# Mixture of experts: the down projection in three fp32r products, gates applied to the gelu outputs on GpSimd, all experts summed in PSUM

**Profile.** How to read it: one execution, slowest core, us unless ns; L and a number is a source line. 1 busy time by engine, 2 the same in 40 slices (tenths; PEclk the granted TensorE clock), 3 DMA queues, 4 the chain that set the end, 5 groups by cost and what they waited for, 6 DMA issues and landing times. The chain is left out here.

```text
span 1576.2 us, 30662 instructions
## 1 busy us (share of the span) xinstructions
PE 1351.2 (86%) x10938; PEld 1039.9 (66%) x10938; DVE 851.8 (54%) x2133; ACT 665.2 (42%) x1380; POOL 300.2 (19%) x291
## 2 busy tenths in 40 slices
PE   3759368756799999589999999999999996899997
PEld 1634335426699999356666666666666665799996
DVE  5553758764633333556666666666666655533333
ACT  2324324341344444145555555555555554344443
POOL 0006344100211111132222222222222201011110
PEclk9869669778699999689999999999999998999999
DMA  4000000000000000000000000000000000000001
GB/s 131 0 1 0 1 1 2 1 0 1 14 21 20 20 20 20 7 6 1 6 3 5 2 5 2 5 2 5 2 5 2 1 3 14 9 26 20 20 20 34
DMA packets 14126, 18.10 MB, mean 11 GB/s; under 512 B 2032, under 2 KB 8560, under 8 KB 13936
## 3 DMA queue, kind: packets, MB, share of 16 engines
q1 hardware_dynamic: 14064, 17.27, 3.7%
HBM read 16.22 MB, written 1.05 MB: 11 GB/s over the span
## 5 line engine op out<-in xcount | busy, mean ns | idle before, releaser
L1092 ACT ACTIVATE layer_prob<-layer_score,layer_neg_max 128x1024 f32<-128x1024 f32 (+7 forms) x256 | 189.0, 741 | 278.1 <-DVE layer_neg_max L1152 160.2
L1360 ACT ACTIVATE layer_hidden<-layer_up,layer_weights 128x512 f32<-128x512 f32 x272 | 185.7, 687 | 242.5 <-PE layer_up L1299 242.1
L1442 DVE SCALAR_TENSOR_TENSOR layer_acc<-layer_down,layer_gates,layer_acc 128x128 f32<-128x128 f32 x512 | 144.3, 345 | 257.8 <-PE layer_down L1305 257.8
L1305 PEld LDWEIGHTS layer_down<-layer_weights,layer_hidden 128*128 128x128 f32 x2176 | 266.6, 193 | 19.5 <-issue 8.9
L1305 PE MATMUL layer_down<-layer_weights,layer_hidden 128*128 128x128 f32 x2176 | 267.8, 277 | 8.1 <-DVE layer_acc L1427 8.1
L1001 PE MATMUL layer_turned<-ident,layer_prob 128*128 128x128 f32 x1152 | 177.1, 281 | 19.4 <-ACT layer_probT L1074 18.5
L1069 DVE COPY layer_probT<-layer_turned 128x384 f32<-128x384 f32 (+1 forms) x192 | 93.4, 487 | 158.4 <-PE layer_turned L1001 157.3
L1001 PEld LDWEIGHTS layer_turned<-ident,layer_prob 128*128 128x128 f32 x1152 | 125.5, 141 | 81.0 <-issue 34.1
L938 POOL TENSOR_TENSOR layer_by_sin<-layer_by_sin,rope 128x512 f32<-128x512 f32 x64 | 81.4, 1271 | 467.3 <-DVE layer_by_sin L1136 467.3
L1019 PE MATMUL layer_out<-layer_probT,layer_v 128*64 128x128 f32 x2304 | 154.0, 278 | 12.1 <-ACT layer_probT L1074 7.7
L982 PE MATMUL layer_score<-layer_k,layer_q 64*128 64x512 f32 (+3 forms) x768 | 160.7, 523 | 2.0 <-ACT layer_prob L1092 2.0
(11 more groups left out here) (190 smaller groups left out, 1876.6 us busy)
## 6 DMA issues: line engine op xcount, KB each, us to landing
layer_weights<-in_experts SPq DMA_DIRECT2D x34, 257.0 KB, 2.7
rope<-in_rope SPq DMA_DIRECT2D x1, 2048.0 KB, 8.6
layer_w_in<-in_attn_in SPq DMA_DIRECT2D x8, 128.0 KB, 2.1
out<-x SPq DMA_DIRECT2D x1, 1024.0 KB, 5.1
layer_w_in<-in_attn_in SPq DMA_DIRECT2D x8, 64.0 KB, 1.8
layer_w_out<-in_attn_out SPq DMA_DIRECT2D x8, 64.0 KB, 1.7
maa_w<-in_maa_w SPq DMA_DIRECT2D x1, 320.0 KB, 7.8
mix_w<-in_mix_w SPq DMA_DIRECT2D x1, 320.0 KB, 7.8
```

The source lines that it names most:

```text
L1092: act.activation(prob[:, n % NPROB, head, 0:P * (i + 1)], score[:, at:at + P * (i + 1)], ACT.Exp, bias=neg_max[:, n, head:head + 1], accum ...
L1305: mm = pe.matmul(down[:, k % 2, P * j:P * j + P], hidden[:, k % 2, m, P * j:P * j + P], weights[:, parity, W2 + P * m:W2 + P * m + P], sta ...
L1360: act.activation(hidden[:, k % 2, m, :], up[:, k % 2, m, :], ACT.Gelu, bias=weights[:, parity, m:m + 1]).then_inc(gelu_done, 1)
L1442: add = dve.scalar_tensor_tensor(out=acc[:, t, :], in0=down[:, k % 2, P * j:P * j + P], scalar=gates[:, bass.ds(i * 2 + (1 + c // NC), 1), t],
```

**Old kernel.**

| what | value |
|---|---|
| time of the profiled execution | 1577.93 us |
| its span | 1576.2 us |
| TensorE busy | 1351.2 us (86%) |
| VectorE busy | 851.8 us (54%) |
| ScalarE busy | 665.2 us (42%) |
| GpSimd busy | 300.2 us (19%) |
| stretch 1400 to 1450 us, in the second layer of experts: busy time of TensorE, VectorE, ScalarE, GpSimd | 50.00, 18.03, 21.99, 5.52 us |
| granted TensorE clock there, as a share of full speed | 1.00 |

**Task.**

```python
def _expert_stack(x, W1, b1, W2, b2):
    h = jax.nn.gelu(jnp.einsum('btd,edf->ebtf', x, W1) + b1[:, None, None, :], approximate=False)
    return jnp.einsum('ebtf,efd->ebtd', h, W2) + b2[:, None, None, :]
shared_enc = _expert_stack(x, sW1, sb1, sW2, sb2).sum(0)
weights = jax.nn.softmax(x @ gW + gb, axis=-1)
topv, topi = jax.lax.top_k(weights, TOP_K)
gated = (jax.nn.one_hot(topi, E_ROUTER, dtype=weights.dtype) * topv[..., None]).sum(axis=-2)
router_out = _expert_stack(x, rW1, rb1, rW2, rb2)
router_enc = jnp.einsum('ebtd,bte->btd', router_out, gated)
return shared_enc + router_enc + x
...
x = x + 0.5 * _L1_ffn_ref(_layernorm(x, axis=-1), ...)
```

**Modification.** W2 becomes the stationary operand of the down projection too, and the hidden values move: three fp32r products of 512 columns for each unit (a unit is one half of the hidden width of one chunk, 8 units an expert). The result has the width on the partitions and the tokens along the columns, so a gate can no longer be a number for each partition: the gate rows are written to DRAM and loaded back spread over all partitions, and GpSimd multiplies the gelu output of each unit of a routed expert by them. The gated hidden values are then rounded to a high part (ScalarE for even units, VectorE for odd ones) and VectorE subtracts it to get the low part. All experts and the bias are summed in four PSUM banks over the whole layer; at the end ScalarE copies the sum out, TensorE transposes it, and VectorE adds it to x. VectorE now splits W1 and W2 of the next expert, and does the gate comparisons between the units of the first two experts, which need no gate.

```diff
+    W1, W2 = 0, F
     ROW = 2 + 2 * F
+    UNITS = 2 * NC
+    HI_LAG, LO_LAG, DOWN_LAG = 2, 2, 5
+    RING, WIDE = 4, 8
+    TURN_AT = 12
+    UNROLLED = 3
+    COMPARISONS = [(e, later) for e in range(R) for later in (False, True) if (e < R - 1 if later else e > 0)]
+    PAIRS = (E - UNROLLED - 2) // 2
...
-        weights = sb("weights", [P, 2, ROW])
-        w_hi, w_lo = sb("w_hi", [P, 2, F], F32R), sb("w_lo", [P, 2, F], F32R)
-        zeros = sb("zeros", [P, F])
+        raw = sb("raw", [P, 2, ROW])
+        w_hi, w_lo = sb("w_hi", [P, 2, 2 * F], F32R), sb("w_lo", [P, 2, 2 * F], F32R)
         n_hi, n_lo = sb("n_hi", [P, NC, 512], F32R), sb("n_lo", [P, NC, 512], F32R)
-        hidden = sb("hidden", [P, 2, 2, 512])
-        acc = sb("acc", [P, NT, D])
+        h, gated = sb("h", [P, RING, 512]), sb("gated", [P, RING, 512])
+        h_hi, h_lo = sb("h_hi", [P, WIDE, 512], F32R), sb("h_lo", [P, WIDE, 512], F32R)
+        gate = sb("gate", [P, 2, NT * P])
...
+        gate_rows = nc.dram_tensor(f"{tag}_gate_rows", [E, NT * P], F32).ap()
+        up = ps("up", [P, RING, 512])
+        acc = ps("acc", [P, NC, 512])
...
+        def by_dve(u):
+
+            return u % 2 == 1
...
+            def load_g(e, parity):
+                sp.dma_start(gate[:, parity, :], gate_rows[bass.ds(e, 1), :].rearrange("a t -> (a t)").partition_broadcast(P))\
+                  .then_inc(g_loaded[parity], 16)
...
+            sp.wait_ge(turned_copied, NC)
+            sp.dma_start(gate_rows, gatesT[0:E, :]).then_inc(g_loaded[0], 16)
+            sp.wait_ge(g_loaded[0], 16)
+            load_g(2, 0)
+            load_g(3, 1)
...
-            def split(parity, e):
-
-                w1 = weights[:, parity, W1:W1 + F]
-                pool.tensor_tensor(w_hi[:, parity, :], w1, zeros[:, :], ALU.add).then_inc(w_rounded, 1)
-                pool.wait_ge(w_rounded, e + 1)
-                pool.tensor_tensor(w_lo[:, parity, :], w1, w_hi[:, parity, :].bitcast(F32), ALU.subtract).then_inc(w_split, 1)
...
+            def expert(e, at, parity):
+                if shared(e):
+                    return
+                for u in range(UNITS):
+                    if u == 0:
+                        pool.wait_ge(g_loaded[parity], (e - parity) * 8 + 16 * (1 - parity))
+                    pool.wait_ge(gelu_done, at + (u + 1))
+                    pool.wait_ge(lo_done, at + (u - RING + 1))
+                    pool.tensor_tensor(gated[:, u % RING, :], h[:, u % RING, :],
+                                       gate[:, parity, 512 * (u // 2):512 * (u // 2) + 512], ALU.mult).then_inc(gated_done, 1)
...
+            def go_up(e, at, u, parity):
+                k, cols = u // 2, slice(W1 + P * (u % 2), W1 + P * (u % 2) + P)
+                if u == 0:
+                    pe.wait_ge(w_step, e * 2 + 2)
+                if known(at):
+                    if at + u < NC * 2 and u % 2 == 0:
+                        pe.wait_ge(n_split, k + 1)
+                    if at + u == RING - 1:
+                        pe.wait_ge(gate_step, 1)
+                    if TURN_AT <= at + u < TURN_AT + RING:
+                        pe.wait_ge(turned_copied, at + u - TURN_AT + 1)
+                    elif at + u >= RING:
+                        pe.wait_ge(gelu_done, at + u - RING + 1)
+                else:
+                    pe.wait_ge(gelu_done, at + (u - RING + 1))
+                slot = up[:, u % RING, :]
+                pe.matmul(slot, w_hi[:, parity, cols], n_hi[:, k, :], start=True, stop=False)
+                pe.matmul(slot, w_hi[:, parity, cols], n_lo[:, k, :], start=False, stop=False)
+                pe.matmul(slot, w_lo[:, parity, cols], n_hi[:, k, :], start=False, stop=True).then_inc(up_done, 1)
+
+            def go_down(e, at, u, parity):
+                k, cols = u // 2, slice(W2 + P * (u % 2), W2 + P * (u % 2) + P)
+                pe.wait_ge(lo_done, at + (u + 1))
+                first = known(e) and e == 0 and u % 2 == 0
+                pe.matmul(acc[:, k, :], w_hi[:, parity, cols], h_hi[:, u, :], start=first, stop=False, skip_group_check=True)
+                pe.matmul(acc[:, k, :], w_hi[:, parity, cols], h_lo[:, u, :], start=False, stop=False, skip_group_check=True)
+                pe.matmul(acc[:, k, :], w_lo[:, parity, cols], h_hi[:, u, :], start=False, stop=(u % 2 == 1),
+                          skip_group_check=True).then_inc(down_done, 1)
+
...
+            def turn_sum(k):
+                pe.wait_ge(hi_done, ALL // 2 + k + 1)
+                pe.wait_ge(gelu_done, ALL - RING + k + 1)
                 for j in range(TPC):
-                    for m in range(2):
-                        mm = pe.matmul(down[:, k % 2, P * j:P * j + P], hidden[:, k % 2, m, P * j:P * j + P],
-                                       weights[:, parity, W2 + P * m:W2 + P * m + P], start=(m == 0), stop=(m == 1))
-                mm.then_inc(down_done, 1)
-
-            pe.wait_ge(w_split, 1)
-            for k in range(NC):
-                pe.wait_ge(n_split, k + 1)
-                if k >= 2:
-                    pe.wait_ge(gelu_done, 2 * (k - 1))
-                up_chunk(k, k, 0)
-                if k >= 1:
-                    pe.wait_ge(gelu_done, 2 * k)
-                    if k >= 3:
-                        pe.wait_ge(acc_done, k - 2)
-                    down_chunk(k - 1, 0)
-
-            pe.wait_ge(gates_done, 1)
-            pe.wait_ge(zeroed, 4)
-            for g in range(NC):
-                if g >= 2:
-                    pe.wait_ge(turned_copied, g - 1)
-                for j in range(TPC):
-                    turn = pe.transpose(side[0:E, g % 2, P * j:P * j + P], gates[:, :, TPC * g + j], s.ident[:, :])
+                    turn = pe.transpose(up[:, k, P * j:P * j + P], summed[:, k, P * j:P * j + P], s.ident[:, :])
                 turn.then_inc(turned_done, 1)
...
+            all_experts(pe, expert)
+            for u in range(UNITS - DOWN_LAG, UNITS):
+                go_down(E - 1, ALL - UNITS, u, 0)
+                if u % 2 == 1 and u >= 3:
+                    turn_sum(u // 2 - 1)
+            turn_sum(NC - 1)
...
+            def round_hidden(e, at, u):
+                wait_gated(act, e, at, u)
+                if not known(at) or at + u >= WIDE:
+                    act.wait_ge(down_done, at + (u - WIDE + 1))
+                act.activation(h_hi[:, u, :], (h if shared(e) else gated)[:, u % RING, :], ACT.Copy).then_inc(hi_done, 1)
...
+                    act.wait_ge(up_done, at + (u + 1))
+                    of, v = lagging(e, u, RING)
+                    if v is not None:
+                        if shared(of):
+                            act.wait_ge(lo_done, at + (u - RING + 1))
+                        else:
+                            act.wait_ge(gated_done, at + (u - RING + 1 - S * UNITS))
+                    act.activation(h[:, u % RING, :], up[:, u % RING, :], ACT.Gelu, bias=raw[:, parity, u % 2:u % 2 + 1])\
+                       .then_inc(gelu_done, 1)
+                    of, v = lagging(e, u, HI_LAG)
+                    if v is not None and not by_dve(v):
+                        round_hidden(of, at if u >= HI_LAG else at - UNITS, v)
...
+            def split(e, parity):
+                w = raw[:, parity, 2:ROW]
+                dve.wait_ge(w_loaded[parity], (e - parity) * 8 + 16)
+                if not known(e) or e >= 2:
+                    dve.wait_ge(down_done, e * UNITS - UNITS)
+                dve.tensor_copy(w_hi[:, parity, :], w).then_inc(w_step, 1)
+                dve.wait_ge(w_step, e * 2 + 1)
+                dve.tensor_tensor(w_lo[:, parity, :], w, w_hi[:, parity, :].bitcast(F32), ALU.subtract).then_inc(w_step, 1)
+
+            def low_hidden(e, at, u):
+                src = (h if shared(e) else gated)[:, u % RING, :]
+                if by_dve(u):
+                    wait_gated(dve, e, at, u)
+                    if not known(at) or at + u >= WIDE:
+                        dve.wait_ge(down_done, at + (u - WIDE + 1))
+                    dve.tensor_copy(h_hi[:, u, :], src).then_inc(dve_rounded, 1)
+                    dve.wait_ge(dve_rounded, e * (UNITS // 2) + (u // 2 + 1))
+                else:
+                    dve.wait_ge(hi_done, e * (UNITS // 2) + (u // 2 + 1))
+                dve.tensor_tensor(h_lo[:, u, :], src, h_hi[:, u, :].bitcast(F32), ALU.subtract)\
+                   .then_inc(lo_done, 1)
...
+            def expert(e, at, parity):
+                for u in range(UNITS):
+                    of, v = lagging(e, u, LO_LAG)
+                    if v is not None:
+                        low_hidden(of, at if u >= LO_LAG else at - UNITS, v)
+                    if known(at):
+                        if at + u == 0:
+                            softmax()
+                        if 3 <= at + u < 3 + NC:
+                            add_normed(at + u - 3)
+                        if at + u < 10:
+                            compare(COMPARISONS[3 * (at + u):3 * (at + u) + 3])
```

(258 more changed lines are left out.)

14 lines of the change are left out of this document (2 added, 12 removed).

**Outcome.** New time over old: 1.0805, so slower.

The kernel after takes 1709.12 us (median of 4 runs, 1706.92 to 1711.38) against 1580.97 us before on the same chip. The ratio is 1.0805, with a 95% interval from 1.0771 to 1.0839: slower by 128 us. The profiled execution took 1708.31 us with a span of 1706.4 us.

A forecast was written before the change was run, and what follows sets the result against it. TensorE bound the kernel before at 3.17 us a chunk; after, GpSimd and VectorE taking turns need 4.2 us, 62 us more a layer, 124 us for two. Predicted 1705 us, range 1620 to 1775.

The forecast's parts named there:

- take turns at SBUF: Routed experts' units: GpSimd's products (1.27 us) and VectorE's subtractions (0.65 to 0.69 us) don't run side by side.
- 4.2 us for a chunk of a routed expert: Turns per chunk: 2 x 1.27 GpSimd, 2 x 0.65 subtractions, about 0.16 weight difference, 0.2 rounding copies; TensorE needs 2.75.
- 62 us more for a layer: 60 chunks of the 15 routed experts, 1.03 us more each; 124 us for two layers, while TensorE waits.
- The rest of a layer: Gate comparisons spread over the first units and a short added end (copy, transposes, add), taken to cancel.
- an estimate of 0.2 us for the rounding copy: VectorE's rounding copies in a routed expert's chunk, put at an estimated 0.2 us of the 4.2.
- The other side: Engines overlap for most of an instruction; TensorE's 2.75 us sets the pace, some 20 us gained a layer; faster 0.12.

**Why the prediction was right.**

- **The main cause.** The forecast was that GpSimd's gate products and VectorE's subtractions take turns at SBUF instead of running side by side, and it holds. With the subtraction replaced by an operation of the same length that reads one tensor from SBUF instead of two (which leaves the rounding error out of the sum), the kernel took 1566.28 us instead of 1709.12; with GpSimd writing for as long but reading hardly anything (which leaves the gate out of 504 of 512 columns) it took 1583.38 us. Either way the 128 us lost against the kernel before, at 1580.97 us, are gone but for 2 us. In both of these runs VectorE's operation lasted 0.69 us, where the subtraction has a mean of 1.14 us beside GpSimd's products. The Trainium skill states the rule on the page "SBUF — State Buffer", under "Who interferes with whom": a VectorE instruction with two SBUF inputs contends with a GpSimd instruction that reads SBUF, but not with one that only writes it. By that rule the subtraction is not held up where GpSimd writes a constant, and that run's trace agrees: none of its 240 subtractions of gated values lasted over 0.70 us.

- **Where the rows said so.** Before the change a comparison of 224 columns with two SBUF inputs took 0.83 us beside a GpSimd operation, and one of 208 columns 0.36 us just after it; in the trace after the change the one of 224 columns itself takes 0.38 us while GpSimd is idle. The steady loop before showed no such conflict: VectorE's accumulation there took one of its inputs from PSUM, and its 512 instructions lasted 0.345 us on average and 0.354 at most, 118 of them beside a GpSimd operation (the row below is of the page before). The change put one two-input VectorE operation next to one GpSimd product in every unit of a routed expert.

```profile
L1442 DVE SCALAR_TENSOR_TENSOR layer_acc<-layer_down,layer_gates,layer_acc 128x128 f32<-128x128 f32 x512 | 144.3, 345 | 257.8 <-PE layer_down L1305 257.8
```

- **The sum.** The forecast was 4.2 us for a chunk of a routed expert instead of 3.17 us, and 62 us more for a layer. In the second layer GpSimd's products run from 1444.87 to 1694.77 us: 249.9 us for 60 chunks, 4.17 us each, so 60 x (4.17 - 3.17) = 60 us. The rest of a layer was taken to cancel. From the layer's first weight load to GpSimd's first product are 1444.87 - 1396.35 = 48.5 us; the kernel before had as many chunks behind it after 1361.64 + 4 x 3.17 - 1330.12 = 44.2 us. That is 4 us more, and the end is as long as before. A layer went from 1570.69 - 1330.12 = 240.6 to 1700.97 - 1396.35 = 304.6 us, 64 us longer, and two make the measured 128 us. The rows from which a layer is counted, its first weight load and the store of the output behind it (the first fence is the kernel before, with the start of its second expert; the second is the change):

```profile
1330.12 213.01 SPq L1244 DMA_DIRECT2D layer_weights<-in_experts  x17
...
1361.64 0.47 PE L1297 MATMUL layer_up<-layer_n_hi,layer_w_hi 128*128 128x512 f32 x1
...
1570.69 0.40 SPq L302 DMA_DIRECT2D out<-x  x1
```

```profile
1396.35 20.00 SPq L1284 DMA_DIRECT2D layer_raw<-in_experts  x3
...
1700.97 0.40 SPq L302 DMA_DIRECT2D out<-x  x1
```

- **Two terms were off and made up for each other.** That the pace came out at the forecast's 4.2 us is in part luck. The forecast added the turns at their full lengths. With the split of the next expert's weights two units earlier, where TensorE no longer waits for weights and VectorE is in work all the time, a chunk without a split took 3.74 us, while 2 x 1.27 + 2 x 0.61 + 0.41 = 4.17 us is what its five instructions take alone (0.61 us is the distance from one start to the next when VectorE's subtractions follow each other). Instructions that take turns still overlap at their ends: behind a product, a weight difference ended 0.55 us after it, where it takes 0.69 us alone. On the other hand the forecast had an estimate of 0.2 us for the rounding copy, which takes 0.41 alone. With the split's share an expert took 15.66 us there, 3.9 us a chunk, 0.3 less than the forecast's sum. And the forecast had no term for the place of the split: as made, VectorE comes to it so late that TensorE waits 3.5 us for an expert's weights, and GpSimd then has nothing to multiply for 2.4 to 3.1 us. Moving it was worth 31.7 us in all, a quarter of the loss. Beside the gate products it is a wait that the turns make long: with the one-input operation the split stood at the same late place, TensorE waited for it 34.5 us in the whole kernel instead of 105.0, and the kernel took 1% less time than before the change. Only the wait before the second shared expert, 3.5 us in each layer, is as long there; GpSimd has no product at that point.

- **The other side.** The forecast put a kernel without the turns at about 1540 us, by 2.75 us a chunk for TensorE. The run with the one-input operation came nearest, 1566.28 us at 3.0 us a chunk. The gain in TensorE's work is there, then, but an expert has 48 products of 0.23 us, 11.0 us, and it took 12.0 us even so. The rounding copies and the weight differences were as before in that run, and some were still held up: copies lasted up to 1.47 us and weight differences up to 1.66, where they take 0.41 and 0.69 us alone.

**What to carry to other kernels.**

Before work is moved to GpSimd, count the SBUF inputs of what VectorE does at the same time. In these traces two-input operations (beside a GpSimd instruction that reads SBUF) and SBUF-to-SBUF copies add to GpSimd's time rather than run beside it, so the sum of both, less about a tenth here for the overlap at their ends, and not the larger, must fit under the engine that sets the pace. An uncontended pair of durations isn't enough for that; look in the trace for a place where the two kinds of instruction already overlap, and read how long they last there. A wait that the trace puts on one instruction (here the weight split) may be the place where a queue's lateness comes out, and moving it gives back only the part that isn't the queue's load: here 31.7 of 128 us.

**What the hardware showed beside that.**

- A copy from SBUF to SBUF with a single input takes turns too, and also with a GpSimd instruction that only writes: with GpSimd writing a constant, the rounding copy had a median of 1.52 us and a minimum of 0.42, while the two-input subtraction stayed at 0.69. So the number of inputs alone doesn't tell: the one-input reduction over an axis of length 1 was not held up by GpSimd's products either, 0.69 us at most over 240. The Trainium skill, on the page "SBUF — State Buffer" under "Who interferes with whom", names copies and casts among the operations that can take the pair of ports shared with GpSimd. This trace agrees for the copy.
- After TensorE's wait of 3.46 us its products came 0.43 us apart from 1612.19 us on, with a granted clock of 0.50 from 1612.2 to 1614.7 us (the lower of its two levels, 1.2 and 2.4 GHz), and 0.23 us apart again from 1615.56 us on. The eight products at the lower level took 3.37 us instead of 8 x 0.23 = 1.84, so 1.5 us belong to the price of that wait. With the split earlier TensorE's longest wait was 1.0 us between 1450 and 1600 us, and the clock was 1.00.
